# Scores one step sooner, tokens turned ahead of the first keys, first queries added up piece by piece

## The chip, the cores and the metric

The kernel runs on the 8 cores of one Trainium2 chip, one batch element on each core; every core holds the whole of the weights in turn, and the cores exchange nothing. The metric is the device time in microseconds of the slowest core.

## What is computed

A gated cross-attention block followed by a gated feed-forward block, for x and ctx of 8 x 128 x 512:

```python
x = x + tanh(g_xattn) * xattn(layernorm(x), ctx, ctx, mask)   # 32 query heads, 8 key/value heads of 128, rope on q and k
x = x + tanh(g_ffn) * ffn(layernorm(x))                        # FF 1792, int4 values with a scale for each group of 128

# xattn: q = query @ wq; k = key @ wk; v = value @ wv; q, k = rope(q), rope(k)
#        softmax(where(mask, q k^T / sqrt(128), -1e9)) @ v, then @ wo
# ffn:   silu(x Wg^T) * (x Wu^T), then Wd^T, with W = q_int * s per group of 128 inputs
```

## The kernel before

Each core handles 128 tokens (S) of width 512 (D, four tiles KT of 128). The attention is a loop over the KV = 8 key/value groups g, each with REP = 4 query heads. For a group the weights are three pieces of 512 KB of wq, wk and wv (piece 0 the keys and values, pieces 1 and 2 the queries, each with two of the four contraction tiles of all heads) and two pieces of 512 KB of wo. After the attention the feed-forward block goes over PAIRS = 7 pairs of 128-wide tiles.

The order of the work on each engine is written out by hand, with semaphores between engines:

- **TensorE (L610 on)**: 64 idle products with zeros (`keep_clock(WARM_UP)`), then for step n: `keys_values(n)` (16 matmuls of 128 columns, L636 and L638), `queries(n)` (32, L647, after both query pieces are in), `score(n-1)` (8 passes, L656), `turn_probs(n-2)` (L666), the output product of group n-3 (L691 in three fp32r passes for the groups in IN_PARTS = 1 to 4, L700 in float32 for the others), `spread_scales` (L680, a row of down-scales spread over the partitions) and `attend(n-2)` (L671). The tokens are turned (L615) after `keys_values(0)`. After step 7 come the products of groups 5, 6 and 7 (the last in two halves, L747), 72 idle products (`KEEP_CLOCK`, L621), the turn of the new x, 24 idle products and the gate and up products (L770) with the down products (L781, L786) three pairs behind.
- **VectorE (L381 on)**: `rotate(g)` applies rope to keys and queries of a group from PSUM (L452 twice, L454, L457), `mask_scores` (L477), `row_maximum` (L482), `invert_sums` (L486), `attended_lo` and `output_weights_lo` (L469, L464: the low parts for the three-pass product), `scale_down(t)` (L434: tile t of the down weights times its spread scales). In each step `rotate(n)` stands ahead of `mask_scores(n-1)`. `split_scales` (L423 to L428) follows the first rotation, `allowed` (L500, from the mask) stands ahead of it.
- **ScalarE (L230 on)**: issues ctx, identity, rope and mask as DMAs, copies the turned tokens (L250), and then in each step `exponentials(n-2)` (L294), `output_weights_hi(n-3)` (L285), `normalise_probs(n-2)` (L302), `copy_values(n)` (L269), `copy_probs(n-2)` (L262) and `copy_attended(n-2)` (L276). The last group's probabilities are normalised on VectorE (`last_probs`).
- **SyncE (L191 on)**: the weight queue. Nine slots for pieces of q, k and v, eight for pieces of wo; a load waits until the slot's earlier user has been read. In loop step g it issues the three pieces of group g + 3, the two wo pieces of group g and a piece of the down weights. **GpSimd** loads the gate and up weights (L586).

PSUM banks: keys and queries of a group lie in a pair of banks by its parity, scores in bank 4, turned probabilities and attended values share bank 5 (`ps_pT`, `ps_oT`) except for the last group, whose two have banks 0 and 1.

## Time and profile before

| | us |
|---|---|
| three runs: median (lowest to highest) | 143.65 (143.01 to 159.81) |
| the profiled execution, slowest core | 142.85 |
| its span, first to last instruction (core 5) | 141.0 |
| spans of the eight cores | 139.2 to 141.0 |
| busy PE, VectorE, ScalarE | 129.6, 90.2, 65.7 |

The span is the stretch between the first and the last instruction of the slowest core; some 1.85 us of the execution lie around it. Engines are named PE (TensorE), PEld (its weight loads), DVE (VectorE), ACT (ScalarE), POOL (GpSimd), SP (SyncE); a q behind the name is the engine's own instruction queue. Idle products count as busy PE.

### The profile page before, as it was taken

The page shows a single profiled execution, that of the slowest core. Times are in us where ns is not written, and L with a number is a line of the kernel's source. Part 1 is how long each engine was busy: PE and PEld are TensorE (multiplying, and loading weights), DVE is VectorE, ACT ScalarE, POOL GpSimd, SP SyncE. Part 2 cuts the span into 40 slices and gives each one's busy share as a digit, 9 for nine tenths or more (in the row PEclk, how much of TensorE's full clock was granted, in tenths as well). Part 3 has the DMA queues.
Part 4 walks back from the last instruction along what each step waited for, and adds up shares of the span by engine and source line. Part 5 has one row for each costly group of instructions (what it writes and reads, how often), then busy time and mean ns, then how long its engine had stood idle before and what let it go on. Part 6 is the DMA issues. An engine that isn't in the chain of part 4 may idle for free.

```text
span 141.0 us, 2672 instructions; the slowest of 8 cores (139.2 to 141.0 us)
## 1 busy us (share of the span) xinstructions
PE 129.6 (92%) x1022; PEld 107.6 (76%) x1022; DVE 90.2 (64%) x180; ACT 65.7 (47%) x201; POOL 12.7 (9%) x19
## 2 busy tenths in 40 slices
PE   7964999999899999799999997795999999999992
PEld 7964999999657987797997995442468999677551
DVE  3600088948573389699699699724066659997942
ACT  2214000083811951961960960394152479987610
POOL 3000000000000000100000110050000006435100
PEclk9997799999999999999999999999999999999999
DMA  4899999999999999999999999529995000000002
GB/s 149 214 290 341 329 319 343 342 355 316 364 340 322 274 301 302 317 282 268 330 344 345 331 293 187 112 30 197 135 149 92 5 2 5 0 2 5 0 0 74
DMA packets 9284, 29.64 MB, mean 210 GB/s; under 512 B 1436, under 2 KB 2076, under 8 KB 9272
## 3 DMA queue, kind: packets, MB, share of 16 engines
q1 hardware_dynamic: 7200, 25.17, 54.1%
q0 software_dynamic: 1008, 3.67, 16.4%
q10 hardware_dynamic: 1064, 0.64, 1.9%
q8 instruction: 8, 0.13, 0.4%
q14 instruction: 4, 0.03, 0.1%
HBM read 32.88 MB, written 0.26 MB: 235 GB/s over the span
## 4 chain that ended last, share of the span: by engine, by line
PE 37%; ACT 22%; DVE 21%; issue 8%; DMA 7%; ACTq 1%; SPq 1%
ACT probs L294 9%; PE ps L781 8%; DMA qkv_w<-in_wqkv 7%; DVE rope_b L452 7%; PE ps L647 6%; ACT probs L302 5%; PE ps L700 5%; PE ps L770 4%; PE ps L621 4%; DVE qkT L454 4%; ACT wo_hi L285 3%; ACT qkv_w L362 3%; DVE qkT L457 3%; DVE scores L477 3%; PE ps L671 3%
## 5 line engine op out<-in xcount | busy, mean ns | idle before, releaser
L647 PE MATMUL ps<-xT,qkv_w 128*128 128x128 f32 x256 | 31.6, 284 | 2.7 <-DMA qkv_w<-in_wqkv 2.7
L647 PEld LDWEIGHTS ps<-xT,qkv_w 128*128 128x128 f32 x256 | 31.2, 201 | 3.1 <-issue 2.9
L294 ACT ACTIVATE probs<-scores,neg_max 128x128 f32<-128x128 f32 x32 | 12.5, 391 | 12.7 <-DVE neg_max L482 11.4
L542 DVE SCALAR_TENSOR_TENSOR qkv_w<-ps,gate_up_s,qkv_w 128x128 f32<-128x128 f32 x56 | 15.4, 343 | 3.4 <-ACT qkv_w L362 3.4
L452 DVE SCALAR_TENSOR_TENSOR rope_b<-ps,rope 64x640 f32<-64x640 f32 x16 | 13.1, 822 | 5.2 <-PE ps L647 4.7
L362 ACT ACTIVATE qkv_w<-ps,gate_up_s 128x128 f32<-128x128 f32 x56 | 15.1, 394 | 2.6 <-PE ps L770 2.6
L434 DVE TENSOR_TENSOR down_w<-ps,down_w 128x512 f32<-128x512 f32 x14 | 9.6, 684 | 7.5 <-PE ps L680 7.5
L770 PE MATMUL ps<-fT_hi,gate_up_w 128*128 128x128 f16 x112 | 12.9, 219 | 0.0
L770 PE MATMUL ps<-fT_lo,gate_up_w 128*128 128x128 f16 x112 | 12.9, 219 | 0.0
L621 PE MATMUL ps<-zeros 128*128 128x128 bf16 x160 | 11.7, 245 | 1.0 <-DVE zeros L409 1.0
L464 DVE TENSOR_TENSOR wo_lo<-wo_w,wo_hi 128x1024 fp32r<-128x1024 f32 x8 | 9.8, 1226 | 4.3 <-ACT wo_hi L285 4.3
L621 PEld LDWEIGHTS ps<-zeros 128*128 128x128 bf16 x160 | 11.3, 112 | 1.3 <-DVE zeros L409 1.0
L586 POOL DMA_DIRECT2D gate_up_w<-in_gate_up_q x7 | 3.9, 561 | 89.9 <-PE ps L638 77.0
L770 PEld LDWEIGHTS ps<-fT_lo,gate_up_w 128*128 128x128 bf16 x112 | 11.0, 98 | 1.0 <-issue 1.0
L770 PEld LDWEIGHTS ps<-fT_hi,gate_up_w 128*128 128x128 bf16 x112 | 11.0, 98 | 0.7 <-issue 0.7
L700 PE MATMUL ps<-wo_w,oT 128*128 128x512 f32 x24 | 11.1, 597 | 0.5 <-ACT oT L276 0.5
L781 PE MATMUL ps<-down_w,hidden 128*128 128x512 f32 x24 | 11.2, 603 | 0.2 <-DVE hidden L560 0.2
L604 POOL TENSOR_TENSOR gate_up<-qkv_w 128x512 f32<-128x512 f32 x6 | 7.6, 1268 | 28.0 <-DVE qkv_w L542 28.0
L636 PEld LDWEIGHTS ps<-cT,qkv_w 128*128 128x128 f32 x64 | 8.1, 192 | 2.4 <-issue 2.4
L656 PE MATMUL ps<-qkT 128*128 128x128 f32 x64 | 8.5, 276 | 1.2 <-DVE scores L477 1.2
L656 PEld LDWEIGHTS ps<-qkT 128*128 128x128 f32 x64 | 7.9, 192 | 2.1 <-DVE qkT L457 1.6
L302 ACT ACTIVATE probs<-probs,inv_sum 128x128 f32<-128x128 f32 x28 | 8.9, 390 | 0.6 <-DVE inv_sum L486 0.5
(72 smaller groups left out, 187.0 us busy)
## 6 DMA issues: line engine op xcount, KB each, us to landing
qkv_w<-in_wqkv SPq DMA_DIRECT2D x24, 512.0 KB, 14.8
wo_w<-in_wo SPq DMA_DIRECT2D x16, 512.0 KB, 18.3
down_w<-in_down_q SPq DMA_DIRECT2D x7, 512.0 KB, 18.9
gate_up_w<-in_gate_up_q POOLq DMA_DIRECT2D x7, 512.0 KB, 9.9
cT<-in_ctx_t ACTq DMA_DIRECT2D x1, 256.0 KB, 3.5
x<-in_x SPq DMA_DIRECT2D x1, 256.0 KB, 3.2
y_out<-x SPq DMA_DIRECT2D x2, 128.0 KB, 1.7
rope<-in_rope ACTq DMA_DIRECT2D x1, 128.0 KB, 10.5
```

Source lines behind the costliest of these rows:

```text
L294: last = nc.scalar.activation(probs[:, g % 2, h, :], scores[:, g % 2, h, :], ACT.Exp, bias=neg_max[:, g % 2, h:h + 1], accum_out=row_sum[: ...
L302: last = nc.scalar.activation(probs[:, g % 2, h, :], probs[:, g % 2, h, :], ACT.Copy, scale=inv_sum[:, g % 2, h:h + 1])
L362: last = nc.scalar.activation(partial[:, j % 2, tile, r, k, :], gate_up_bank(j, u)[:, k, :], ACT.Copy, scale=gate_up_s[:, 2 * j + tile, r, ...
L452: nc.vector.scalar_tensor_tensor(turned[there], kq[here], QK_SCALE, rope[here, 1, :].unsqueeze(1).broadcast_to((HALF, REP + 1, S)), ALU.mu ...
L464: nc.vector.tensor_tensor(wo_lo[:, g % 2, piece, :], wo_w[:, i % WO_SLOTS, :], wo_hi[:, g % 2, piece, :].bitcast(F32), ALU.subtract).then_ ...
L542: last = nc.vector.scalar_tensor_tensor(part, gate_up_bank(j, u)[:, 2 + k, :], gate_up_s[:, 2 * j + tile, r, 2 + k:3 + k], part, ALU.mult, ...
L621: nc.tensor.matmul(ps_idle, zeros[:], zeros[:], start=True, stop=True)
L647: last = nc.tensor.matmul(ps_kq[g % 2][:, (h + 1) * S:(h + 2) * S], queries_of(g, h, kt), xT[:, kt, :], start=(kt == 0), stop=(kt == KT - 1))
L656: last = nc.tensor.matmul(ps_s[:, h * S:(h + 1) * S], qkT[:, g % 2, (h + 1) * S:(h + 2) * S], qkT[:, g % 2, 0:S], start=True, stop=True)
L700: last = nc.tensor.matmul(ps_y, oT[:, g % 2, h * DH:(h + 1) * DH], wo_w[:, piece % WO_SLOTS, first:first + D], start=(g == 0 and h == 0), ...
L770: last = nc.tensor.matmul(gate_up_bank(j, u)[:, k, :], gate_up_w[:, 2 * j + tile, r, k, :], part[:, k, :], start=(i == 0), stop=(i == 1))
L781: last = nc.tensor.matmul(ps_ffn, hidden[:, j % 2, tile, :], down_w[:, 2 * j + tile, :], start=(j == 0 and tile == 0), stop=(j == PAIRS - ...
```

## The change

SyncE issues wo of groups 0 and 1 in loop step 0 and that of group g + 1 in step g. ScalarE issues the identity ahead of ctx, and rope and mask only after the copy of the turned tokens. TensorE idles with 56 products, turns the tokens, then makes keys and values of group 0, 12 more idle products and the first queries by pieces: a product with zeros over 512 columns starts the bank, then each piece's matmuls are added. From step 4 on `score(n-1)` stands ahead of `queries(n)`; on VectorE `mask_scores(n-1)` and `row_maximum(n-1)` stand ahead of `rotate(n)`, and on ScalarE exponentials, the normalising and the split of the output weights are those of one group later than before. `score(7)` comes right after step 7. `turn_probs(7)` waits no more for the copy of the attended values of group 6, as it writes another bank. The idle products before the second turn are 44 instead of 72, those after it 14 instead of 24, and the first gate unit waits for the two halves of `fT_lo` one by one.

```diff
--- before.py
+++ after.py
@@ -58,8 +58,8 @@
...
 LAG = 3
-WARM_UP = 64
-KEEP_CLOCK = 72
+WARM_UP = 56
+KEEP_CLOCK, KEEP_CLOCK_EARLY = 44, 12
 EPS = 1e-5
...
@@ -91,7 +91,7 @@
...
         std, rstd, newton, neg_half_var = sb("std", [P, 1]), sb("rstd", [P, 1]), sb("newton", [P, 1]), sb("neg_half_var", [P, 1])
-        eps, table_out, zeros = sb("eps", [P, 1]), sb("table_out", [P, 4]), sb("zeros", [P, P], BF16)
+        eps, table_out, zeros = sb("eps", [P, 1]), sb("table_out", [P, 4]), sb("zeros", [P, QW], BF16)
 
...
@@ -217,8 +217,10 @@
...
                         load_qkv(g + AHEAD, piece)
-                for piece in range(WO_PIECES):
-                    load_wo(g, piece)
+                for later in ((0, 1) if g == 0 else (g + 1,)):
+                    if later < KV:
+                        for piece in range(WO_PIECES):
+                            load_wo(later, piece)
                 if g < PAIRS:
...
@@ -229,10 +231,8 @@
...
         def _(act):
+            act.dma_start(ident[:], ident_d).then_inc(ident_in, 16)
             act.dma_start(cT[:].rearrange("p k t -> p (k t)"), ctx_d).then_inc(ctx_in, 16)
-            act.dma_start(ident[:], ident_d).then_inc(ident_in, 16)
-            act.dma_start(rope[:].rearrange("p a h -> p (a h)"), rope_d).then_inc(rope_in, 16)
-            act.dma_start(mask[:], mask_d).then_inc(mask_in, 16)
 
...
@@ -248,6 +248,8 @@
...
             nc.scalar.activation(xT[:], ps_xT, ACT.Copy).then_inc(xT_done, 1)
+            act.dma_start(rope[:].rearrange("p a h -> p (a h)"), rope_d).then_inc(rope_in, 16)
+            act.dma_start(mask[:], mask_d).then_inc(mask_in, 16)
             load_table(ACT.Exp, 1)
...
@@ -302,42 +304,40 @@
...
 
-            for n in range(KV):
-                if n == 2:
-                    exponentials(0)
-                    copy_values(n)
-                    normalise_probs(0)
-                elif n == 3:
-                    copy_values(n)
-                    copy_probs(0)
-                    exponentials(1)
-                    normalise_probs(1)
-                    copy_attended(0)
-                    copy_probs(1)
-                    copy_attended(1)
-                else:
-                    if n >= 4:
-                        exponentials(n - 2)
-                        output_weights_hi(n - 3, [0])
-                        normalise_probs(n - 2)
-                        output_weights_hi(n - 3, [1])
-                    copy_values(n)
-                    if n >= 4:
-                        copy_probs(n - 2)
-                        copy_attended(n - 2)
-                if n == 3:
-                    act.dma_start(gains[:, 0:1], gx_d.partition_broadcast(P)).then_inc(gains_in, 16)
-                    act.dma_start(gains[:, 1:2], gf_d.partition_broadcast(P)).then_inc(gains_in, 16)
-                    act.dma_start(gate_up_s[:].rearrange("p t r k -> p (t r k)"), gate_up_s_d).then_inc(gate_up_s_in, 16)
+            def gate_factors():
+                act.wait_ge(gains_in, 32)
+                nc.scalar.activation(gains[:], gains[:], ACT.Tanh).then_inc(gains_done, 1)
+
+            copy_values(0)
+            copy_values(1)
+            exponentials(0)
+            copy_values(2)
+            normalise_probs(0)
+            copy_values(3)
+            copy_probs(0)
+            exponentials(1)
+            normalise_probs(1)
+            copy_attended(0)
+            copy_probs(1)
+            exponentials(2)
+            output_weights_hi(1)
+            copy_attended(1)
+            normalise_probs(2)
+            act.dma_start(gains[:, 0:1], gx_d.partition_broadcast(P)).then_inc(gains_in, 16)
+            act.dma_start(gains[:, 1:2], gf_d.partition_broadcast(P)).then_inc(gains_in, 16)
+            act.dma_start(gate_up_s[:].rearrange("p t r k -> p (t r k)"), gate_up_s_d).then_inc(gate_up_s_in, 16)
+            for n in range(4, KV):
+                copy_values(n)
+                if n - 2 in IN_PARTS:
+                    output_weights_hi(n - 2)
+                exponentials(n - 1)
+                copy_probs(n - 2)
+                normalise_probs(n - 1)
+                copy_attended(n - 2)
                 if n == 5:
-
-                    act.wait_ge(gains_in, 32)
-                    nc.scalar.activation(gains[:], gains[:], ACT.Tanh).then_inc(gains_done, 1)
-
-            exponentials(KV - 2)
-            normalise_probs(KV - 2)
+                    gate_factors()
+            copy_probs(KV - 2)
             exponentials(KV - 1)
-            copy_probs(KV - 2)
             copy_attended(KV - 2)
...
@@ -486,30 +486,30 @@
...
             dve.wait_ge(rope_in, 16)
-            for n in range(KV):
-                if n >= 4:
-                    attended_lo(n - 3)
+            dve.wait_ge(mask_in, 16)
+            nc.vector.tensor_scalar(allowed[:], mask[:], 0.0, None, ALU.not_equal).then_inc(allow_done, 1)
+            rotate(0)
+            split_scales()
+            for n in range(1, 4):
                 if n >= 2:
                     invert_sums(n - 2)
-                if n >= 4:
-                    output_weights_lo(n - 3, [0])
-                    scale_down(2 * n - 7)
-                    output_weights_lo(n - 3, [1])
-                if n == 0:
-                    dve.wait_ge(mask_in, 16)
-                    nc.vector.tensor_scalar(allowed[:], mask[:], 0.0, None, ALU.not_equal).then_inc(allow_done, 1)
                 rotate(n)
-                if n == 0:
-                    split_scales()
-                if n >= 1:
-                    mask_scores(n - 1)
-                    row_maximum(n - 1)
-                if n >= 3:
-                    scale_down(2 * n - 6)
+                mask_scores(n - 1)
+                row_maximum(n - 1)
+            invert_sums(2)
+            scale_down(0)
+            for n in range(4, KV):
+                attended_lo(n - 3)
+                output_weights_lo(n - 3)
+                mask_scores(n - 1)
+                row_maximum(n - 1)
+                scale_down(2 * n - 7)
+                rotate(n)
+                invert_sums(n - 1)
+                scale_down(2 * n - 6)
 
...
             row_maximum(KV - 1)
-            invert_sums(KV - 2)
             scale_down(FT - 5)
...
@@ -618,7 +618,7 @@
...
                 for _ in range(products):
-                    nc.tensor.matmul(ps_idle, zeros[:], zeros[:], start=True, stop=True)
+                    nc.tensor.matmul(ps_idle, zeros[:, 0:P], zeros[:, 0:P], start=True, stop=True)
 
...
@@ -647,6 +647,16 @@
...
 
+            def first_queries():
+
+                nc.tensor.matmul(ps_kq[0][:, S:S + QW], zeros[:, 0:P], zeros[:], start=True, stop=False)
+                for piece in QUERIES:
+                    pe.wait_ge(qkv_in[piece], 16)
+                    for h in range(REP):
+                        for kt in range((piece - 1) * HK, piece * HK):
+                            last = nc.tensor.matmul(ps_kq[0][:, (h + 1) * S:(h + 2) * S], queries_of(0, h, kt), xT[:, kt, :], start=False, stop=(h == REP - 1 and kt == KT - 1))
+                last.then_inc(q_done, 1)
+
             def score(g):
...
@@ -659,7 +669,7 @@
...
                 pe.wait_ge(probs_done, g + 1)
-                if g >= 1:
+                if 1 <= g < KV - 1:
 
...
@@ -701,37 +711,48 @@
...
 
-            for n in range(KV):
+            def spread_first(n):
+                spread_scales(2 * n - 7)
+
+            def spread_second(n):
+                spread_scales(2 * n - 6)
+
+            pe.wait_ge(ident_in, 16)
+            pe.wait_ge(x_normed, 1)
+            turn_tokens(ps_xT, x_norm, range(KT), x_turned)
+            keys_values(0)
+            keep_clock(KEEP_CLOCK_EARLY)
+            pe.wait_ge(xT_done, 1)
+            first_queries()
+            for n in (1, 2):
                 keys_values(n)
-                if n == 0:
-                    pe.wait_ge(ident_in, 16)
-                    pe.wait_ge(x_normed, 1)
-                    turn_tokens(ps_xT, x_norm, range(KT), x_turned)
-                    pe.wait_ge(xT_done, 1)
-                if n == 3:
-                    turn_probs(0)
-                if n >= 4:
-                    spread_scales(2 * n - 7)
                 queries(n)
-                if n == 3:
-                    attend(0)
-                if n >= 1:
-                    score(n - 1)
-                if n >= 3:
-                    turn_probs(n - 2)
-                    (output_in_parts if n - 3 in IN_PARTS else output_product)(n - 3)
-                    spread_scales(2 * n - 6)
-                if n == KV - 1:
-                    score(n)
-                if n >= 3:
-                    attend(n - 2)
-
-
+                score(n - 1)
+            keys_values(3)
+            turn_probs(0)
+            queries(3)
+            attend(0)
+            score(2)
+            turn_probs(1)
+            output_product(0)
+            spread_second(3)
+            attend(1)
+            for n in range(4, KV):
+                keys_values(n)
+                spread_first(n)
+                score(n - 1)
+                queries(n)
+                turn_probs(n - 2)
+                output_in_parts(n - 3)
+                spread_second(n)
+                attend(n - 2)
+
+            score(KV - 1)
+            turn_probs(KV - 2)
             spread_scales(FT - 5)
             output_product(KV - 3)
-            turn_probs(KV - 2)
+            attend(KV - 2)
             spread_scales(FT - 4)
-            attend(KV - 2)
             turn_probs(KV - 1)
...
@@ -755,7 +776,6 @@
...
             keep_clock(KEEP_CLOCK // 3)
-            pe.wait_ge(fT_lo_done, 2)
 
...
@@ -766,6 +786,9 @@
...
                     for k in range(KT):
+                        if unit == 0 and k % HK == 0:
+
+                            pe.wait_ge(fT_lo_done, k // HK + 1)
                         for i, part in enumerate((fT_hi, fT_lo)):
...
```

## Rows read from the trace of the kernel before

**Rows 1.** Busy time by stretch, core 5: stretch, sum, engines, clock, DMA share, GB/s
```profile
70.00:80.00 10.00, 10.00 (x71) 8.93 (x71) 8.95 (x12) 5.28 (x18) 0.53 (x1) 1.00 0.99 336
```
**Rows 2.** The same view, core 5, at the first queries
```profile
14.00:15.00 1.00, 1.00 (x6) 1.00 (x6) 0.00 (x0) 0.00 (x0) 0.00 (x0) 0.50 0.89 326
```
**Rows 3.** Timeline of core 5's start: start, us, engine, line, operation, idle before
```profile
12.60 5.44 PE L647 MATMUL ps<-xT,qkv_w 128*128 128x128 f32 x32 [2.72 <-DMA qkv_w<-in_wqkv]
...
18.07 1.68 DVE L452 SCALAR_TENSOR_TENSOR rope_b<-ps,rope 64x640 f32<-64x640 f32 x2 [4.43 <-PE ps L647]
...
23.43 1.67 DVE L452 SCALAR_TENSOR_TENSOR rope_b<-ps,rope 64x640 f32<-64x640 f32 x2 [0.28 <-PE ps L647]
```
**Rows 4.** Timeline of core 0: the queries of group 1
```profile
18.64 3.81 PE L647 MATMUL ps<-xT,qkv_w 128*128 128x128 f32 x32 [1.01 <-DMA qkv_w<-in_wqkv]
```
**Rows 5.** Timeline of core 1: the normalised x
```profile
8.63 0.55 DVE L407 TENSOR_SCALAR x_norm<-x,mean_var,rstd 128x512 f32<-128x512 f32 x1
```
**Rows 6.** DMA issues of ScalarE, core 5: count, KB each, us from issue to landing
```profile
rope<-in_rope ACTq DMA_DIRECT2D x1, 128.0 KB, 10.5
ident<-in_identity ACTq DMA_DIRECT2D x1, 64.0 KB, 6.3
```
**Rows 7.** Timeline of core 5: a wait in step 5, the starts of steps 6 and 7
```profile
57.23 0.50 PE L680 MATMUL ps<-s_parts,row_of 128*128 128x512 f32 x1 [0.77 <-DVE down_w L434]
...
66.32 1.05 PE L636 MATMUL ps<-cT,qkv_w 128*128 128x128 f32 x8
...
77.12 1.05 PE L636 MATMUL ps<-cT,qkv_w 128*128 128x128 f32 x8
```
**Rows 8.** Timeline of core 5: what VectorE and ScalarE hand each other
```profile
73.44 1.67 DVE L452 SCALAR_TENSOR_TENSOR rope_b<-ps,rope 64x640 f32<-64x640 f32 x2
...
77.33 0.60 ACT L276 ACTIVATE oT_hi<-ps 128x512 fp32r<-128x512 f32 x1 [3.25 <-PE ps L671]
...
78.70 0.68 DVE L469 TENSOR_TENSOR oT_lo<-ps,oT_hi 128x512 fp32r<-128x512 f32 x1
...
80.74 1.27 ACT L302 ACTIVATE probs<-probs,inv_sum 128x128 f32<-128x128 f32 x4
80.86 1.23 DVE L464 TENSOR_TENSOR wo_lo<-wo_w,wo_hi 128x1024 fp32r<-128x1024 f32 x1 [0.77 <-ACT wo_hi L285]
```
**Rows 9.** Timeline of core 5 after step 7
```profile
88.42 1.13 PE L656 MATMUL ps<-qkT 128*128 128x128 f32 x8 [1.18 <-DVE scores L477]
...
98.09 0.63 PE L666 MATMUL ps<-ident,probs 128*128 128x128 f32 x4 [0.78 <-ACT oT L276]
...
101.13 1.02 PE L671 MATMUL ps<-pT,v 128*128 128x512 f32 x2
...
103.58 3.61 PE L747 MATMUL ps<-wo_w,oT 128*128 128x256 f32 x16
```
**Rows 10.** Timeline of core 5 between attention and gate products
```profile
107.27 4.19 PE L621 MATMUL ps<-zeros 128*128 128x128 bf16 x72
...
109.44 0.74 DVE L407 TENSOR_SCALAR x_norm<-x,mean_var,rstd 128x256 f32<-128x256 f32 x2
...
111.73 0.66 ACT L351 ACTIVATE fT_hi<-ps 128x256 f16<-128x256 f32 x2 [1.46 <-PE ps L615]
...
113.09 0.22 PE L770 MATMUL ps<-fT_hi,gate_up_w 128*128 128x128 f16 x1
```
**Rows 11.** One line's DMAs: landings of group 7's queries
```profile
L198 SPq DMA_DIRECT2D qkv_w<-in_wqkv x2: 327/986/1645, 49.5 to 49.9; - x2
...
DMA to landing us min/median/max: 19.8/20.1/20.5
```
**Rows 12.** The same view: landings of group 4's wo
```profile
L206 SPq DMA_DIRECT2D wo_w<-in_wo x2: 439/483/527, 51.6 to 52.0; - x2
...
DMA to landing us min/median/max: 20.6/21.0/21.4
```
**Rows 13.** Timeline of core 5: GpSimd waits for the last wo piece
```profile
93.40 2.11 POOL L586 DMA_DIRECT2D gate_up_w<-in_gate_up_q x4 [9.66 <-DMA wo_w<-in_wo]
```

## Prediction

> **What bounds the kernel now.** I read the page's slices first, then the busy time by stretch, the chain that ended last, and the timeline. The middle of the attention belongs to TensorE: between 70 and 80 us PE is busy for 10.00 of 10 us at clock 1.00, VectorE for 8.95, ScalarE for 5.28, and the DMA engines are 0.99 busy at 336 GB/s [rows 1]. One step of the group loop lasts 77.12 - 66.32 = 10.80 us [rows 7], all of it matmul issue. So inside a steady step no order of the same work can save anything. Time can be won only where PE stands still: at the start, where it waits for weights; in step 5, where it waits 0.77 us for a VectorE operation [rows 7]; after the last step, where it waits for scores, attended values and probabilities in turn [rows 9]; and before the gate products, where 72 filler matmuls and the new tokens meet [rows 10]. Behind the first gate product the kernel is untouched, so what is won earlier is kept.
>
> **The start.** PE's first query matmul on core 5 waits for its second weight piece until 12.60 us, and the 32 take 5.44 us instead of 3.81 us as on core 0 [rows 3, 4], since the clock had fallen to 0.50, the 1.2 GHz level, after PE had idled [rows 2, 3]. Group 0 is then rotated at 18.07, the down-scales are split until 23.15, and group 1 is rotated at 23.43, after 0.28 us of waiting for its queries [rows 3]. From there to the end the slowest cores run alike. The new order turns the tokens first, adds 12 fillers, and starts the first queries on one piece. Half of them (16 x 0.112 = 1.8 us; 0.112 is core 0's 3.81 less 0.2 of drain, over 32) runs before the last piece is there, so group 0's queries end near 12.5 + 1.8 = 14.3 instead of 18.0. The added zeroing matmul is one 512-column pass; the 0.50 us of the spread product [rows 7] bounds it from above and 0 from below; I take 0.2, hidden under the wait for a piece. But that gain doesn't go through: the second group's queries need the sixth piece, and on core 0, whose clock never fell, PE waited for it until 18.64 [rows 4]. The queue in front of it keeps its bytes, for rope and mask (192 KB, 0.6 us at 336 GB/s) still pass before it. So group 1 is rotated at 18.6 + 3.8 = 22.4 on the worst core against 23.43: **-1.05 us**. The lower bound of the gain is 0 (pieces later), the upper 1.5.
>
> The price is that rope and mask are now issued only after the token copy. On core 1 x is normalised at 8.63 + 0.55 = 9.18 [rows 5]; the turn and the hand to ScalarE take 0.43 (the later turn began when the 72 fillers had been issued, at 111.30, and its copy at 111.73 [rows 10]), so rope is issued near 9.7. How long it flies then, no row shows. Below: it landed 4.2 us more after issue than ident ahead of it on the same queue; above: its own 10.5 us from issue to landing [rows 6]. I take 5, near the lower end, since nothing is now ahead of it in its queue: rope at 14.8, mask (half the bytes) by 16.9 at the latest, `allowed` 0.2. Rotation of group 0 may start as late as 22.4 - (23.15 - 18.07) = 17.3 without harm. Cost taken: 0; at the upper end it is 9.7 + 10.5 + 1.2 + 0.2 - 17.3 = 4.3 us. The Trainium skill (DMA: Bandwidth & Descriptors, Queues, rings and completion order) says that each DMA engine goes round the queue rows packet by packet; by that a late rope isn't put behind the weight pieces that SP has queued, and the sum stays as it is. Behind rope in ScalarE's queue stand the mask, then the down-scale rows; who waits for those is the split after the first rotation, 3.4 us later, so they have cover.
>
> **Groups 0 to 2** keep their order on VectorE and ScalarE, and that chain (scores, exponentials, sums, next rotation) sets them; the shift of -1.05 is passed on unchanged. Three things move at step 3: exponentials(2), the split of output weights 1 (2 x 1.04) and normalise(2) now stand before the small DMA issues, and copy_attended(1) waits about 1.2 us for them. VectorE's first step 4 runs 0.2 to 0.5 us late; PE doesn't ask for its result within the step.
>
> **Steps 4 to 7.** PE does the same work: 10.8 each. Scores now go ahead of the queries, so rotate(n) is asked for a step later, and scale_down sits before it. This removes the stall of step 5, where PE at 57.23 waited behind a rotation, 0.77 busy-idle, 1.0 in the step length: **-1.0 us**. What could take its place is the loop between ScalarE and VectorE, as each now hands to the other once a step. I add whole durations: normalise 1.27, copy_attended 0.60, attended_lo 0.68, two output_weights_lo 2 x 1.23 = 2.46, then rotate, mask, maximum and one scale_down, which took 78.70 - 73.44 = 5.26 together, the reciprocal of four columns, for which I allow 0.2 under the 0.68 of a whole row [rows 8], and 0.03 for each of four hands. That is 10.57 against PE's 10.80: it fits, with 0.2 to spare; overlap of neighbours makes it nearer 10.2.
>
> The weights move too: SP queues each output group ahead of the next query pieces. A piece is 512 KB, 1.56 us at 336 GB/s. Group 7's queries land two pieces later, 49.9 + 20.5 + 3.1 = 73.5 [rows 11]; they are wanted at about 74.7 + 2.9 = 77.6. Output group 4 is split a step earlier, at 63.9 + 2.3 = 66.2; it landed last at 52.0 + 21.4 = 73.4 [rows 12] and goes four pieces forward, to 67.2. ScalarE is then about 1 us late, with exponentials, copy_probs and attend behind it; attend wants its input at 63.9 + 9.96, and 67.2 + 1.04 + 1.65 + 0.6 = 70.5. Covered, by 3.4 us. The last output piece landed by 93.40 [rows 13] and is wanted near 97.6. Cost taken: 0.
>
> **After step 7.** The last product starts 103.58 - 77.12 = 26.46 us after step 7 does [rows 7, 9]. After: step 10.80; score(7) 8 x 0.112 = 0.90, its rotation being over at 10.1; wait for copy_attended(5), which queues behind normalise(6), 0.35; turn 0.36 to 0.45; spread 0.25; eight output products 8 x 0.43 = 3.44; attend(6) 0.86; spread 0.25; turn and six products 101.13 - 98.09 = 3.04 (0.45 and 6 x 0.43); a wait for copy_attended(6), now behind exponentials(7), 0.25; attend(7) to the last product 103.58 - 101.13 = 2.45 [rows 9]. Sum 23.0 with the turn at 0.4: **-3.45 us**. The gain is the stalls of 1.18 and 0.78 and the issue gaps beside them and between (spread and attend each waited for a copy). Dropping turn_probs(7)'s wait for copy_attended(6) is part of it.
>
> **Before the gate products.** x is normalised by 109.44 + 0.74 = 110.18, but the turn starts at 111.30 behind 72 fillers that began at 107.27, one each 0.056 us (4.03 over 72). 44 of them end 28 x 0.056 = 1.57 us sooner, at 109.73. The second turn then starts at 110.22, its copy 0.43 later at 110.65, fT_lo at about 111.16 to 111.54, and the third step of unit 0 at 111.63, with four matmuls (0.22) left instead of eight from 113.09: unit 0 is issued by 111.85 against 113.53: **-1.65 us** [rows 10]. The 14 fillers are over by 111.2, so they cover without blocking.
>
> Sum: -1.05 - 1.0 - 3.45 - 1.65 = -7.15 us. The profiled execution took 142.85 us (span 141.0 and 1.85 around it); it becomes 135.7. The median of the runs shown, 143.65, stands 0.8 above it, the lowest, 143.01, 0.2 above. I add 0.2: **135.9 us**, its own range 134.3 to 137.4.
>
> **Rivals.**
> (a) *Rope late.* If it flies 8 us or more on the cores whose x comes late, rotation 0 becomes the start of everything: 2 to 4.3 us back, 137.9 to 140.2; I take 138.2. For: its 10.5 us. Against: that was behind ident. 0.12.
> (b) *Weights late.* Output group 4 or group 7's queries land more than 3.4 to 4.1 us after my estimate; ScalarE stands in order at the split, and PE behind it. A 2 to 3 us stall: 138.4. For: DMA share 0.99. Against: PE waits for no weight in steps 4 to 7 now. 0.07.
> (c) *Loop longer than PE's step.* 0.7 us over in each of four steps and again in the tail, 11.5: +3, 138.9. For: only 0.2 spare in the conservative sum. 0.05.
> (d) *Slower: the clock falls in the dense steps.* Work without a gap on eight cores might be granted less. At the 1.2 GHz level a step of 10.8 becomes 21.6; one whole step at that level, +10.8, already gives 146.7, and that is where it decides. For: the 0.50 of [rows 2]. Against: there PE had been idle, and the dense stretch shows 1.00 [rows 1]. 0.03. The Trainium skill (TensorE: Matmul & The Clock Gate, Seeing it yourself) states a current limit for a die whose cores run dense matmuls, at 13/16 of the clock; the trace of dense steps at 1.00 doesn't show it, and by it the four steps and the tail, some 60 us, would take 14 us more.
> (e) *The change doesn't do what it says:* start and tail stalls are replaced by waits on the same operations, only steps 5 and fillers win: -2.6, 141.0. 0.03.
>
> **From cases to numbers.** The likeliest holds 0.70; (a), (b), (c) end faster by over 2% (below 140.8) too: 0.93 with rounding down of (a)'s far end. Same, (e) and that far end: 0.04. Slower, (d): 0.03. Two per cent is about what a measurement of this kernel can tell from no change. The range 134.0 to 139.6 takes in (a) to (c) at their prices and leaves out their ends, (d) and (e).
>
> **What would show it.** Right: the first queries start near 10 to 11 us in two halves; group 1's rotation at 22.0 to 22.4 on all cores, clocks 1.00; steps 4 to 7 at 10.8 with PE gapless; score(7) straight after attend(5); last product 23 us after step 7's start; the turn at 109.9 less the shift. Wrong: `allowed` waiting for the mask past 17 us (a), a wo_hi or a query waiting on a DMA in steps 4 to 7 (b), a step over 11 us with PE waiting for roped or oT_lo (c), PEclk below 1.00 past 20 us (d).

## The result, and the profile after

The changed kernel is faster: the ratio of its time to that of the kernel before is **0.959, 95% interval 0.949 to 0.969**, so it saves some 5.8 us of 143. The executions of the changed kernel on which the ratio rests took 137.34 and 137.62 us, where 135.9 had been forecast; the gain of 7 us came to under 6.

The plain medians don't show this: they are 151.81 us (137.34 to 153.61, 4 runs) after and 151.53 us (143.01 to 159.81, 4 runs) before, since in some executions of either kernel two or more cores are granted a lower TensorE clock, in the profiled one after (151.79 us) cores 2 to 5, with 0.81 from about 45 us on. Every row below is read from the cores beside them, core 7 above all. Span and mean granted clock of the cores of that execution:

```profile
core 0: 134.6 us, clock 1.000
core 1: 134.8 us, clock 0.986
core 2: 149.7 us, clock 0.867
core 3: 150.0 us, clock 0.867
...
core 6: 134.8 us, clock 0.987
core 7: 135.1 us, clock 1.000
```

Core 7's span of 135.1 us, the longest beside those four, is what answers to the 141.0 us of the slowest core before: 5.9 us less, as in the ratio, where 7.15 less were forecast. The busy time by stretch of core 7 answers to [rows 1, 2] (the columns are the same):

```profile
14.00:15.00 1.00, 1.00 (x12) 1.00 (x11) 0.00 (x0) 0.00 (x0) 0.00 (x0) 1.00 0.98 338
...
70.00:80.00 10.00, 10.00 (x71) 8.91 (x71) 8.18 (x12) 4.19 (x15) 0.53 (x1) 1.00 1.00 327
```

The first queries of core 7 now run at clock 1.00 with twice the matmuls in the microsecond (12 against 6), and the dense middle is as dense as it was. Core 7's timeline at the start, in reply to [rows 3, 4]:

```profile
7.05 0.34 ACTq L251 DMA_DIRECT2D rope<-in_rope  x1
7.42 0.57 ACTq L252 DMA_DIRECT2D mask<-in_mask  x1
...
11.63 3.73 PE L657 MATMUL ps<-xT,qkv_w 128*128 128x128 f32 x32
...
17.97 3.81 PE L647 MATMUL ps<-xT,qkv_w 128*128 128x128 f32 x32 [0.81 <-DMA qkv_w<-in_wqkv]
18.15 0.23 DVE L490 TENSOR_SCALAR allowed<-mask 128x128 uint8<-128x128 f32 x1 [11.91 <-DMA mask<-in_mask]
18.41 1.68 DVE L452 SCALAR_TENSOR_TENSOR rope_b<-ps,rope 64x640 f32<-64x640 f32 x2
...
23.52 1.68 DVE L452 SCALAR_TENSOR_TENSOR rope_b<-ps,rope 64x640 f32<-64x640 f32 x2
```

The queries of group 0 (L657) end at 15.4, 2.7 us sooner than before. Nothing comes of it: VectorE waits 11.91 us, until 18.15, for the mask. Group 0 is rotated at 18.41 (18.07 before) and group 1 at 23.52 (23.43 before), directly behind the split of the scales and 1.7 us after its own queries are there. ScalarE's DMA issues on core 7, from issue to landing in the last column, beside [rows 6]:

```profile
cT<-in_ctx_t ACTq DMA_DIRECT2D x1, 256.0 KB, 7.6
rope<-in_rope ACTq DMA_DIRECT2D x1, 128.0 KB, 9.5
ident<-in_identity ACTq DMA_DIRECT2D x1, 64.0 KB, 3.2
mask<-in_mask ACTq DMA_DIRECT2D x1, 64.0 KB, 10.6
```

The steps, the tail and the gate products, core 7, in reply to [rows 7, 9, 10, 13]:

```profile
65.34 1.05 PE L636 MATMUL ps<-cT,qkv_w 128*128 128x128 f32 x8
...
76.12 1.05 PE L636 MATMUL ps<-cT,qkv_w 128*128 128x128 f32 x8
...
86.05 1.02 PE L681 MATMUL ps<-pT,v 128*128 128x512 f32 x2
...
86.91 1.05 PE L666 MATMUL ps<-qkT 128*128 128x128 f32 x8
...
88.23 0.63 PE L676 MATMUL ps<-ident,probs 128*128 128x128 f32 x4 [0.26 <-ACT oT L278]
...
92.48 2.12 POOL L586 DMA_DIRECT2D gate_up_w<-in_gate_up_q  x4 [8.88 <-DMA wo_w<-in_wo]
...
99.20 3.61 PE L768 MATMUL ps<-wo_w,oT 128*128 128x256 f32 x16
...
102.89 2.63 PE L621 MATMUL ps<-zeros 128*128 128x128 bf16 x44
...
105.06 0.73 DVE L407 TENSOR_SCALAR x_norm<-x,mean_var,rstd 128x256 f32<-128x256 f32 x2
...
106.12 0.94 PE L621 MATMUL ps<-zeros 128*128 128x128 bf16 x14
106.99 0.22 PE L793 MATMUL ps<-fT_hi,gate_up_w 128*128 128x128 f16 x1
```

These marks locate the whole gain. Step 6 starts at 65.34 against 66.32 [rows 7], 0.98 sooner: the start gave nothing and the stall of step 5 is gone. The last product starts at 99.20 against 103.58 [rows 9], 4.38 sooner, so the tail gave 3.40. The first gate product starts at 106.99 against 113.09 [rows 10], 6.10 sooner, so the shorter row of fillers gave 1.72. From the first gate product to the end it is 28.1 us against 27.9, so 0.2 us is lost there.

### The profile page after: what moved, and what is told of

Read it like the earlier page. It is cut to its first block, busy times and chain, and to the rows that moved or that the text cites. A ratio compares the mean times of both kernels' runs of the same rounds, so it can differ in the third digit from the quotient of the medians.

```text
span 150.0 us, 2604 instructions; the slowest of 8 cores (134.6 to 150.0 us)
## 1 busy us (share of the span) xinstructions
PE 142.4 (95%) x989; PEld 117.7 (78%) x989; DVE 89.9 (60%) x180; ACT 66.8 (45%) x201; POOL 12.7 (8%) x19
## 4 chain that ended last, share of the span: by engine, by line
PE 77%; DVE 9%; DMA 7%; ACT 4%; issue 2%; DVEq 0%
PE ps L647 11%; PE ps L793 10%; PE ps L804 9%; PE ps L701 8%; PE ps L710 8%; PE ps L621 7%; DMA mask<-in_mask 7%; PE ps L681 5%; PE ps L666 4%; DVE rope_b L452 3%; PE ps L636 3%; PE ps L638 3%; PE ps L768 3%; PE ps L676 3%; PE ps L690 3%; ACT probs L296 2%
## 5 line engine op out<-in xcount | busy, mean ns | idle before, releaser
L647 PE MATMUL ps<-xT,qkv_w 128*128 128x128 f32 x224 | 29.0, 294 | 0.6 <-DMA qkv_w<-in_wqkv 0.6
L647 PEld LDWEIGHTS ps<-xT,qkv_w 128*128 128x128 f32 x224 | 28.4, 210 | 0.7 <-issue 0.7
L542 DVE SCALAR_TENSOR_TENSOR qkv_w<-ps,gate_up_s,qkv_w 128x128 f32<-128x128 f32 x56 | 15.5, 344 | 5.9 <-ACT qkv_w L362 5.9
L793 PE MATMUL ps<-fT_lo,gate_up_w 128*128 128x128 f16 x112 | 15.1, 239 | 0.0
L793 PE MATMUL ps<-fT_hi,gate_up_w 128*128 128x128 f16 x112 | 15.1, 239 | 0.0
L804 PE MATMUL ps<-down_w,hidden 128*128 128x512 f32 x24 | 13.6, 710 | 0.0
L793 PEld LDWEIGHTS ps<-fT_lo,gate_up_w 128*128 128x128 bf16 x112 | 12.1, 108 | 1.3 <-issue 1.3
L793 PEld LDWEIGHTS ps<-fT_hi,gate_up_w 128*128 128x128 bf16 x112 | 12.1, 108 | 0.9 <-issue 0.9
L710 PE MATMUL ps<-wo_w,oT 128*128 128x512 f32 x24 | 12.6, 668 | 0.0
L636 PE MATMUL ps<-cT,qkv_w 128*128 128x128 f32 x64 | 9.3, 293 | 1.3 <-DMA cT<-in_ctx_t 1.3
L666 PEld LDWEIGHTS ps<-qkT 128*128 128x128 f32 x64 | 9.2, 211 | 1.5 <-issue 1.1
## 6 DMA issues: line engine op xcount, KB each, us to landing
gate_up_w<-in_gate_up_q POOLq DMA_DIRECT2D x7, 512.0 KB, 10.8
```

Source lines behind the costliest of these rows:

```text
L542: last = nc.vector.scalar_tensor_tensor(part, gate_up_bank(j, u)[:, 2 + k, :], gate_up_s[:, 2 * j + tile, r, 2 + k:3 + k], part, ALU.mult, ...
L636: nc.tensor.matmul(ps_kq[g % 2][:, 0:DH], keys_values_of(g, kt, 0), cT[:, kt, :], start=(kt == 0), stop=(kt == KT - 1))
L647: last = nc.tensor.matmul(ps_kq[g % 2][:, (h + 1) * S:(h + 2) * S], queries_of(g, h, kt), xT[:, kt, :], start=(kt == 0), stop=(kt == KT - 1))
L666: last = nc.tensor.matmul(ps_s[:, h * S:(h + 1) * S], qkT[:, g % 2, (h + 1) * S:(h + 2) * S], qkT[:, g % 2, 0:S], start=True, stop=True)
L710: last = nc.tensor.matmul(ps_y, oT[:, g % 2, h * DH:(h + 1) * DH], wo_w[:, piece % WO_SLOTS, first:first + D], start=(g == 0 and h == 0), ...
L793: last = nc.tensor.matmul(gate_up_bank(j, u)[:, k, :], gate_up_w[:, 2 * j + tile, r, k, :], part[:, k, :], start=(i == 0), stop=(i == 1))
```

## The experiments

My theory after the result: the start gained nothing because rope and mask, issued at 7 us, fly for 7 to 11 us; the other three terms hold. The rival on the start: the sixth weight piece or a fallen clock sets group 1's rotation, so that earlier tables would bring nothing. All edits are to the changed kernel unless it is said otherwise, and all ratios are to the kernel before.

### What holds the start

**Tables issued early.** The whole of the change, with rope and mask back in the first issues:

```diff
             act.dma_start(cT[:]..., ctx_d).then_inc(ctx_in, 16)
+            act.dma_start(rope[:]..., rope_d).then_inc(rope_in, 16)
+            act.dma_start(mask[:], mask_d).then_inc(mask_in, 16)
...
             nc.scalar.activation(xT[:], ps_xT, ACT.Copy).then_inc(xT_done, 1)
-            act.dma_start(rope[:]..., rope_d).then_inc(rope_in, 16)
-            act.dma_start(mask[:], mask_d).then_inc(mask_in, 16)
```

> Changed kernel with rope and mask issued right behind identity and ctx again. Theory (the late mask holds the first rotation, which on the changed kernel starts at 17.2 to 18.4 us on all cores, and through the split of the down-scales the second, at 22.9 to 23.5): allowed no longer waits past 14 us, the first rotation starts when the first queries end, near 14.5, the second when the queries of group 1 end, 21.9 to 22.6 on a core that keeps its clock; span down by 0.6 to 1.1 us. Rival (192 KB ahead of the weights push the sixth piece back by 0.6 us, and the pieces set the start): second rotation stays at 22.9 to 23.4, no change.

Measured: 135.85 us, ratio 0.9475 (0.9415 to 0.9535); the slowest core's span is 133.6. Core 0:

```profile
13.01 0.23 DVE L490 TENSOR_SCALAR allowed<-mask 128x128 uint8<-128x128 f32 x1 [5.71 <-DMA mask<-in_mask]
15.09 1.67 DVE L452 SCALAR_TENSOR_TENSOR rope_b<-ps,rope 64x640 f32<-64x640 f32 x2 [1.85 <-PE ps L657]
18.23 3.81 PE L647 MATMUL ps<-xT,qkv_w 128*128 128x128 f32 x32 [1.40 <-DMA qkv_w<-in_wqkv]
22.08 1.67 DVE L452 SCALAR_TENSOR_TENSOR rope_b<-ps,rope 64x640 f32<-64x640 f32 x2 [1.92 <-PE ps L647]
```

The mask is now there before the queries, VectorE waits for PE in both rotations, and group 1's is at 21.3 to 22.2 on the eight cores against 22.9 to 23.5 in the changed kernel. That is the start as I had forecast it (22.0 to 22.4), and the time is the 135.9 us forecast. So the tables set the start of the changed kernel, and the rival falls on six of its cores; on cores 1 and 6, where the clock had fallen too, group 1's rotation waited another 0.92 and 0.17 us for its queries. The two ratios' intervals still overlap. With the tables early it is the sixth piece, waited for 1.40 us until 18.23, that sets group 1's rotation. The mask still flew 10.8 us, from its issue at 2.15.

**The split of the scales later.** The split now stands behind the maxima of group 0, so that group 1's rotation hasn't to wait for it, though `allowed` is as late as before.

```diff
             rotate(0)
-            split_scales()
...
                 row_maximum(n - 1)
+                if n == 1:
+                    split_scales()
```

> Changed kernel with the split of the down-scales moved from behind the first rotation to behind the first row maximum, where VectorE waits 1.7 us for exponentials anyway. Theory (late tables plus the 1.7 us split hold the second rotation): first rotation unchanged at 17.2 to 18.4, second at the end of group 1's queries, 21.9 to 22.6, span down by 0.6 to 1.1 us; on a core whose clock falls while its queries run (5.4 us instead of 3.8) the second rotation stays at 23.2, so the slowest core may gain less. Rival (pieces set the start): second rotation at 22.9 or later, no change.

Measured: ratio 0.9611 (0.9516 to 0.9705), from executions of 137.61 to 137.97 us: no gain in time. On seven cores group 1's rotation moved to 21.6 to 23.1 and their spans are 133.0 to 134.5; on core 4 it waited 2.42 us for PE, and its span is 135.8:

```profile
18.93 5.44 PE L648 MATMUL ps<-xT,qkv_w 128*128 128x128 f32 x32 [2.03 <-DMA qkv_w<-in_wqkv]
...
24.41 0.82 DVE L452 SCALAR_TENSOR_TENSOR rope_b<-ps,rope 64x640 f32<-64x640 f32 x1 [2.42 <-PE ps L648]
```

Those 32 queries took 5.44 us instead of 3.81, after 2.03 us of idle: the slowest core was held by a second thing. On the rest the split had been in the way, since without it the rotation came sooner under tables as late as before; for the time the run is inconclusive.

**The mask alone behind.** `allowed` and its wait follow the first rotation, so that this waits only for rope.

```diff
-            dve.wait_ge(mask_in, 16)
-            nc.vector.tensor_scalar(allowed[:], ...)
             rotate(0)
+            dve.wait_ge(mask_in, 16)
+            nc.vector.tensor_scalar(allowed[:], ...)
```

> Changed kernel with VectorE's wait for the mask, and the allowed flags made of it, moved behind the first rotation; rope is still waited for. It tells rope from mask: if it is the mask that holds the rotation, the first rotation starts at 15 to 16.8 (rope's landing), the second at the end of group 1's queries unless the mask (17.2 to 18.0) plus 0.2 and the split put it at 19.9 or so, which is earlier; span down by 0.6 to 1.1 us. If rope holds it, first rotation unchanged at 17.2 or later and no change.

Measured: 136.51 us, ratio 0.9536 (0.9465 to 0.9606), spans 132.6 to 134.8. The first rotation still waits for a table, now rope, and stands at 15.5 to 16.9 on the eight cores instead of 17.2 to 18.4. Core 0:

```profile
15.47 1.68 DVE L452 SCALAR_TENSOR_TENSOR rope_b<-ps,rope 64x640 f32<-64x640 f32 x2 [9.06 <-DMA rope<-in_rope]
```

So in the changed kernel it was the mask, behind rope, that held the first rotation. Group 1's is now at 21.2 to 23.3; on core 3, the latest, the queries had to wait for their piece until 19.50. The interval overlaps that of the changed kernel, so the time alone doesn't tell the two apart.

**Both, and fillers.** The two edits together and 20 fillers ahead of group 1's queries, against the fallen clock. Of the edit only the fillers are shown:

```diff
...
             for n in (1, 2):
                 keys_values(n)
+                if n == 1:
+                    keep_clock(20)
                 queries(n)
```

> Changed kernel with the split later and the mask behind, as in the two runs before, and 20 idle products (1.1 us) between the keys and the queries of group 1, where TensorE waits 0.6 to 1.9 us for a weight piece and the clock then fell to its lower level on two of eight cores. Theory: the fillers keep the clock at 1.00 on all cores, queries of group 1 take 3.8 us everywhere, second rotation 21.8 to 22.6 on all cores, span of the slowest core down by 0.9 to 1.5 us, about 0.9 per cent below the changed kernel. Rival: the clock still falls on some core, and the slowest core stays where it was.

Measured: 136.51 us, ratio 0.9525 (0.9459 to 0.959). Six cores rotate group 1 at 21.1 to 22.2; core 1 does at 24.48 and core 7 at 24.08, with spans of 135.9 and 135.5 against 132.5 to 133.7 on the six. Group 1's queries take 3.8 us on all eight cores, so behind the fillers the clock didn't fall there; the two late cores were held by something else. On core 7, at clock 1.000, rope came at 18.24 and the sixth piece at 20.23. Core 1 had waited for ctx, which now stands behind the identity:

```profile
10.04 2.07 PE L637 MATMUL ps<-cT,qkv_w 128*128 128x128 f32 x8 [2.78 <-DMA cT<-in_ctx_t]
```

In that wait its clock fell (0.50 from 10 to 12 us), the eight matmuls took 2.07 us instead of 1.16, and the first rotation stood at 18.00, behind the first queries.

**The start alone.** The kernel before, with only the new start: token turn first, 12 fillers, the queries by pieces, rope and mask late.

```diff
...
-            for n in range(KV):
...
+            turn_tokens(ps_xT, x_norm, range(KT), x_turned)
+            keys_values(0)
+            keep_clock(KEEP_CLOCK_EARLY)
+            pe.wait_ge(xT_done, 1)
+            first_queries()
+            for n in range(1, KV):
                 keys_values(n)
-                if n == 0:
...
-                    turn_tokens(ps_xT, x_norm, range(KT), x_turned)
...
```

> The kernel before with the start of the changed one alone: tokens turned first, 56 and 12 idle products, first queries by pieces in a zeroed bank, identity first, rope and mask after the copy of the tokens. Theory (the late mask gives back what the queries win): first queries end 3 to 4 us sooner, first rotation at 17.5 to 18.5, second at 22.9 to 23.5 as before; ratio to the kernel before 0.996 to 1.003. Rival (the start as forecast, 1.05 us): second rotation 22.4 at most, ratio 0.993.

Measured: 143.34 us, ratio 1.0043 (1.0016 to 1.0071): a little slower than the kernel before. Core 3, the slowest:

```profile
18.78 1.68 DVE L452 SCALAR_TENSOR_TENSOR rope_b<-ps,rope 64x640 f32<-64x640 f32 x2
...
23.89 1.68 DVE L452 SCALAR_TENSOR_TENSOR rope_b<-ps,rope 64x640 f32<-64x640 f32 x2
```

Both rotations are 0.5 to 0.7 us later than those of the slowest core before [rows 3], and the ratio is 0.4% above 1. This is the part of the change that doesn't pay.

**Tables early, queries in one block.** As the first experiment, with `queries(0)` in the place of `first_queries()`.

```diff
-            first_queries()
+            queries(0)
```

> Changed kernel with rope and mask issued early, and the first queries as one block after both pieces instead of piece by piece in a zeroed bank. Theory (the sixth piece sets the second rotation): first queries end 1.8 us later, first rotation at 16.7 to 17.2, split over at 21.8 to 22.3, second rotation 21.9 to 22.4; at most 0.3 us more than with the pieces, ratio 0.9475 to 0.9505. On a core whose clock falls in the longer wait for the second piece the first queries take 5.4 us and it is 1 us more. Rival (the piecewise sum carries the start): +1 us or more in every execution, 0.955.

Measured: 136.88 us (135.53 to 137.5), ratio 0.9518 (0.9465 to 0.9572), which overlaps the first experiment's interval. Core 0:

```profile
16.42 1.68 DVE L452 SCALAR_TENSOR_TENSOR rope_b<-ps,rope 64x640 f32<-64x640 f32 x2 [3.45 <-PE ps L647]
...
18.01 3.74 PE L647 MATMUL ps<-xT,qkv_w 128*128 128x128 f32 x32
...
21.78 1.68 DVE L452 SCALAR_TENSOR_TENSOR rope_b<-ps,rope 64x640 f32<-64x640 f32 x2 [0.28 <-PE ps L647]
```

The first rotation is 1.3 us later than with pieces (15.09), the second is not (22.08 with pieces). With pieces PE then waits for the sixth piece until 18.23; in one block group 1's queries start at 18.01 without a wait. So the pieces' gain ends at the sixth piece, as in the forecast. What they are worth in time stays open: the two medians differ by 1.0 us, the ratios by 0.0043, or 0.6 us, within their intervals.

**The best start.** Tables early and 12 fillers ahead of group 1's queries.

```diff
+            act.dma_start(rope[:]..., rope_d).then_inc(rope_in, 16)
+            act.dma_start(mask[:], mask_d).then_inc(mask_in, 16)
...
-            act.dma_start(rope[:]..., rope_d).then_inc(rope_in, 16)
-            act.dma_start(mask[:], mask_d).then_inc(mask_in, 16)
...
                 keys_values(n)
+                if n == 1:
+                    keep_clock(KEEP_CLOCK_EARLY)
```

> Changed kernel with rope and mask issued early as in the run that did this alone, and 12 idle products (0.67 us) between the keys and the queries of group 1, where TensorE waited 0.5 to 1.4 us for a weight piece. Theory: the second rotation stays at 21.3 to 22.2 us, and fewer cores lose clock there; ratio to the kernel before 0.943 to 0.948 against 0.9475 without the products. Rival (idle products only delay the queries): 0.949 or more.

Measured: 135.48 us, ratio 0.9458 (0.9416 to 0.95), spans 132.7 to 133.6, every clock at 0.998 or more. It beats both kernels: its interval stays clear of the 0.9601 (0.9555 to 0.9646) of the kernel with one wait back, below, which has the changed kernel's start and was timed beside it. Against the tables alone (0.9475) the fillers' share can't be told.

### The middle, the tail and the fillers

**The middle alone.** Start and fillers as before, the rest as changed (ctx first, rope and mask early, keys first, `queries(0)`, 72 and 24 fillers, one wait ahead of the gate units).

```diff
-WARM_UP = 56
-KEEP_CLOCK, KEEP_CLOCK_EARLY = 44, 12
+WARM_UP = 64
+KEEP_CLOCK, KEEP_CLOCK_EARLY = 72, 12
...
+            keys_values(0)
...
             turn_tokens(ps_xT, x_norm, range(KT), x_turned)
-            keys_values(0)
-            keep_clock(KEEP_CLOCK_EARLY)
             pe.wait_ge(xT_done, 1)
-            first_queries()
+            queries(0)
...
```

> The changed kernel with the start and the idle products (64, 72, 24, one wait) of the kernel before: only the new order of scores, copies, splits and weight loads from step 3 on, and turn_probs(7) without its wait. Theory: step 5 loses its 1.0 us stall, steps 4 to 7 last 10.8 each, the last product starts 23.0 us after step 7 instead of 26.5; span down by 4.45 us against the kernel before, ratio 0.969. Rival (part of the gain needs the earlier start or is given back behind it): ratio 0.975 or more.

Measured: 138.76 us, ratio 0.9696 (0.9666 to 0.9726). On core 1 the steps start at 43.80, 54.56, 65.35 and 76.14, and the last product at 99.20, 23.06 us after step 7. The gain of 3.0% is 4.3 us.

**Fillers back.** The changed kernel with the old row of fillers.

```diff
-KEEP_CLOCK, KEEP_CLOCK_EARLY = 44, 12
+KEEP_CLOCK, KEEP_CLOCK_EARLY = 72, 12
...
             keep_clock(KEEP_CLOCK // 3)
+            pe.wait_ge(fT_lo_done, 2)
...
-                        if unit == 0 and k % HK == 0:
-
-                            pe.wait_ge(fT_lo_done, k // HK + 1)
```

> The changed kernel with 72 and 24 idle products and one wait for fT_lo again. Theory: the 72 end 1.57 us later, past the normalised x, the turn starts behind them, first gate product 1.65 us later; ratio to the kernel before 0.959 + 0.0115 = 0.971. Rival (the gate stage catches up, as ScalarE sets it): 0.962 or less.

Measured: 139.28 us, ratio 0.9731 (0.9693 to 0.9768), 0.0139 above the changed kernel's, or 2.0 us. On core 0 the first gate product starts 9.50 us after the last product does (108.95 and 99.45); it is 7.79 on core 7 of the changed kernel. The three parts add up: +0.4% for the start alone, -3.0% for the middle and -1.4% for the fillers make -4.0%, against the -4.1% of the whole change.

**Queries first.** The old order on PE alone, in steps 4 to 7: this asks each rotation a step's worth of matmuls sooner.

```diff
-                score(n - 1)
                 queries(n)
+                score(n - 1)
                 turn_probs(n - 2)
```

> The changed kernel with queries(n) ahead of score(n-1) again on TensorE in steps 4 to 7, VectorE and ScalarE as changed. It tells whether the place of the scores carries the gain. Theory: VectorE asks for the scores before the rotation, so mask, maximum, scale_down, rotation and the second scale_down run 3.6 us later in each step; spread_scales(2n-7) then waits for that scale_down behind the keys and values, and the loop spread, queries, score, mask, maximum, scale, rotate, invert, scale is 0.31 + 3.57 + 1.09 + 0.75 + 0.61 + 0.60 + 3.31 + 0.20 + 0.74 = 11.2 us against 10.8: PE waits 1 us in step 5 and 0.4 in each later one, and the tail starts with rotation 7 late; span up by 2 to 5 us against the changed kernel, ratio 0.973 to 0.99. Rival (the order of ScalarE and VectorE alone carries it): within 0.5 us of the changed kernel.

Measured: 141.28 us, ratio 0.9857 (0.9823 to 0.9892); core 4's steps start at 44.09, 55.41, 66.74 and 78.08, 11.3 us each, and its last product stands 25.16 us after step 7:

```profile
65.78 1.12 PE L681 MATMUL ps<-pT,v 128*128 128x512 f32 x2 [0.28 <-ACT pT L264]
...
90.30 1.16 PE L666 MATMUL ps<-qkT 128*128 128x128 f32 x8 [0.72 <-DVE qkT L457]
...
92.27 0.63 PE L676 MATMUL ps<-ident,probs 128*128 128x128 f32 x4 [0.81 <-ACT oT L278]
```

The length of the steps was as expected, the place not: attend waits each step for copy_probs, which stands behind the exponentials, and these got their scores late. In the tail, 2.1 us longer than the changed kernel's 23.08, score(7) waits 0.72 us for the roped keys, where the changed kernel shows no wait, and turn_probs(6) 0.81 us for the attended values, where it shows 0.26.

**One wait back.** `turn_probs(7)` waits again for the copy of group 6.

```diff
-                if 1 <= g < KV - 1:
+                if g >= 1:
```

> Changed kernel with turn_probs(7) waiting for copy_attended(6) again, as the kernel before had it. The turn started at 93.46 us on core 7 while that copy ran from 93.43 to 94.03, and the products behind the turn waited for the same copy anyway. Theory: the turn's 0.36 us comes behind the copy instead of beside it, +0.4 us, ratio 0.962. Rival (the wait carried a larger part of the 3.45 us of the tail): +1 us or more, 0.966 or more.

Measured: 137.7 us, ratio 0.9601 (0.9555 to 0.9646), against 0.9592: the times can't tell them apart. The rows can. Core 2:

```profile
95.71 0.63 PE L676 MATMUL ps<-ident,probs 128*128 128x128 f32 x4 [0.54 <-ACT oT L278]
```

`turn_probs(7)` waits 0.54 us for the copy, and the last product starts 23.53 us after step 7 (101.20 and 77.67) instead of 23.08. So the wait that the change dropped was worth 0.45 us, as expected here (0.4).

**The old queue.** SyncE issues `wo(g)` in step g again.

```diff
-                for later in ((0, 1) if g == 0 else (g + 1,)):
-                    if later < KV:
-                        for piece in range(WO_PIECES):
-                            load_wo(later, piece)
+                for piece in range(WO_PIECES):
+                    load_wo(g, piece)
```

> Changed kernel with the weight queue of the kernel before: wo of group g in loop step g. It prices late weights. Theory: wo of group 4 lands near 73 us, where ScalarE asks for it at 67; its split, the exponentials, copy_probs(4) and attend(4) queue behind it and TensorE waits some 1.5 to 2.5 us in step 6, less in steps 4 and 5; ratio 0.967 to 0.98. Rival (ScalarE's slack covers it, and query pieces that land sooner help): within 0.5 us of the changed kernel, 0.963 or less.

Measured: 139.1 us, ratio 0.9692 (0.9645 to 0.9739), 1.4 us more than the kernel with one wait back, which was timed beside it. Core 3's steps 4 and 5 are 10.8 us long, step 6 is 12.38:

```profile
71.94 1.06 ACT L285 ACTIVATE wo_hi<-wo_w 128x1024 fp32r<-128x1024 f32 x1 [4.45 <-DMA wo_w<-in_wo]
...
76.63 1.13 PE L679 MATMUL ps<-pT,v 128*128 128x512 f32 x2 [1.32 <-ACT pT L262]
```

ScalarE waits 4.45 us for an output piece, exponentials and copy_probs queue behind it, and PE stands still for 1.32 us at attend. So the earlier output weights are a condition of the new order, not an extra.

## Why the prediction missed, step by step

**The step that failed is the price of the late tables.** The prediction put the start at -1.05 us and wrote of rope: "I take 5, near the lower end, since nothing is now ahead of it in its queue". Over the eight cores rope flew 7.1 to 9.5 us and the mask 9.0 to 10.6. The reason given was what failed. Before, the mask flew 11.2 us from its issue at 2.15 on core 5, and I read the long flights as time spent behind ident in the same queue. Issued at 7.42 on core 7 with its queue empty but for rope, it flew 10.6; so 5.3 us of later issue became 4.7 us of later landing. What makes the flight so long isn't shown, as no run has the tables without the stream of weights.

The limit that the prediction itself gave for group 0's rotation, 17.3, was passed by 1.1 us on core 7 (18.41), and 22.4 + 1.1 = 23.5 is where group 1's rotation stands (23.52). The model of the start was right and this term of it mis-sized: the mask was to land at 16.9, 7.2 us behind rope's issue at 9.7; it landed at 18.0, 11.0 us behind rope's issue at 7.05. That is 3.8 us more of flight, less 2.65 us of earlier issue, for x was normalised by 6.7 us on every core where the forecast took core 1's 9.18. That the second error took most of the first away was luck.

Rival (a), to which 0.12 was given, is what happened, at 1.05 us instead of its 2 to 4.3; the kernel with the tables early stands at the forecast, 1.3 us ahead by its latest rotation of group 1 (22.21 against 23.52) and 1.7 us by the ratios.

Beside this the prediction cited the Trainium skill (DMA: Bandwidth & Descriptors, Queues, rings and completion order), by which a DMA engine goes round its queue rows packet by packet, so that a late rope isn't put behind the weight pieces. The trace agrees as far as rope overtook pieces that SP had queued before it: on core 7 a piece issued at 5.9 landed 16.8 us later, rope, issued at 7.05, after 9.5. But going round didn't make it short: those 9.5 us were for 128 KB, while the core moved 321 GB/s. The measurement decides.

**The sixth piece** held as forecast: group 1's queries wait for it until 17.97 (18.64 in [rows 4]), and in the kernel with early tables it is what group 1's rotation waits for. The sign "clocks 1.00" didn't hold: on core 1 the clock fell at group 1's queries, on core 6 ahead of the first ones.

**Steps 4 to 7.** Forecast 10.80 each, measured 10.79 and 10.78; stall of step 5 gone, -0.98 for -1.0. The loop between VectorE and ScalarE fits, with little to spare. (The durations that the prediction lists for it add up to 10.59, not 10.57.) Core 7's rotation in step 6:

```profile
72.03 1.67 DVE L452 SCALAR_TENSOR_TENSOR rope_b<-ps,rope 64x640 f32<-64x640 f32 x2 [0.55 <-PE ps L647]
```

VectorE had been idle 0.55 us when its queries came, 0.33 to 0.56 over steps 5 to 7, where the sum of whole durations had left 0.2. Rival (c) falls. Rival (b), weights late, falls for the changed kernel, and the old queue shows that its mechanism is real.

**The tail.** Forecast 23.0 us from step 7 to the last product, measured 99.20 - 76.12 = 23.08: -3.38 for -3.45. Of the waits, 0.26 for copy_attended(5) stood for 0.35. The middle alone gives 4.3 us, for the 4.45 of steps and tail. That `turn_probs(7)` lost its wait was named as part of it, and is 0.45 us of it.

**The fillers.** Forecast -1.65, measured -1.72 by the rows and 2.0 by the ratios of the kernel with the fillers back.

**The sum.** 135.9 forecast, + 1.05 for the start + 0.2 behind the gate products = 137.15, against 137.34 measured. The range, 134.0 to 139.6, holds these two times; it doesn't hold the plain median, 151.81. For that median a second step failed: the sum started from 143.65, the median of three times of which one was 159.81, and put nothing for a granted clock of 0.81, on the ground that the one trace at hand shows 1.00 in the dense steps.

**Rival (d), the clock.** What it set out, a step at the 1.2 GHz level, is seen nowhere in the dense steps. But at 60 to 80 us core 2 shows the clock at 0.81 in the dense steps while core 7 shows 1.00:

```profile
60.00:80.00 20.00, 20.00 (x123) 18.33 (x122) 13.91 (x20) 9.38 (x28) 0.00 (x0) 0.81 1.00 308
```

The prediction's sentence on the Trainium skill (TensorE: Matmul & The Clock Gate, Seeing it yourself) spoke of a current limit at 13/16 = 0.8125 of the clock, and its price of 14 us is close to the 15 between core 3 and core 7. The trace agrees with the level; of each die only two cores show it here, where the page speaks of the whole die. That the current is the cause no trace shows. The kernel before has executions of 159 to 160 us too, in which two cores of a die, or all four, show a mean clock of 0.82 to 0.87, so it isn't what the change did, and no run here ties it to the order of the work. Rival (e) fell with the tail.

## What to carry to other kernels

- Small tables that are issued behind a full stream of weights don't come soon because their own queue is empty. Price them by the flights of the same size in the same loaded stretch, and issue them before anything has to wait for them; moving an issue back moves the landing by nearly as much.
- Between engines that hand to each other in turn, adding the whole durations of a loop and comparing the sum with the bound engine's step told that the loop fits (steps of 10.8 us, measured 10.79), and adding durations along TensorE's order gave the tail within 0.1 us. It also says what must come with the order: here the output weights a step sooner.
- Time gained before a join is worth what the latest of the join's other inputs leaves of it. Test each part of a change alone, and read the rows beside the times: one of the three parts here cost a little, hidden behind the others' gain, and the dropped wait's 0.45 us stood in the rows while the ratio couldn't show it.

## What the runs showed that was not expected

- A 64 KB mask flew 10.1 to 11.8 us over the eight cores when it was issued at 2.15 us, among the first DMAs, and 9.0 to 10.6 when it was issued at 7.3 to 8.1.
- With ident issued ahead of it, ctx (256 KB) took 6.3 to 8.4 us over the eight cores instead of 3.5 to 6.3, and the first keys on core 7 waited 1.85 us for it, until 8.86. On core 7 that cost nothing, since the first rotation waits for the mask until 18.15. But on core 6 of the changed kernel a wait of 2.52 us for ctx was followed by a granted clock of 0.50 (12 to 14 us), and in the run with both edits and fillers the core that waited longest for it, 2.78 us, was the slowest. So the identity's place is a part of the new start that no run has tested alone.
- After 1.91 us of idle at group 1's queries core 1's clock fell; core 7 was idle there for 0.81 us and kept it. The idle time alone doesn't tell: core 3 of the run with the mask alone behind was idle for 2.10 us there and kept its clock. Core 1's timeline, and its busy time by stretch:

```profile
17.71 5.44 PE L647 MATMUL ps<-xT,qkv_w 128*128 128x128 f32 x32 [1.91 <-DMA qkv_w<-in_wqkv]
```

```profile
18.00:20.00 2.00, 2.00 (x14) 2.00 (x13) 1.90 (x4) 0.00 (x0) 0.00 (x0) 0.60 0.96 301
```

- The fallen clock is the second thing that holds the slowest core once the tables don't: group 1's queries take 5.44 us instead of 3.81 on one core of the changed kernel (core 1), on core 4 with the split later and on cores 2, 4 and 7 with one wait back; with the tables early it fell there on no core of the profiled execution.
